# A graph layer's attention-weighted one-hot, made by the scalar engine in five scaled copies

## The diff under test

The product of `hot` and `a` leaves VectorE. ScalarE makes it instead, in the same turn as the sigmoid of that supertile and right behind it, as five activations `Copy` on 128x32 with the tile's column of `a` as scale. The semaphore `s_ahot` is now raised by ScalarE.

```diff
--- before.py
+++ after.py
@@ -654,6 +654,7 @@
             act.sem_inc(s_tabs, 1)
             act.sem_inc(s_r, START)
             act.sem_inc(s_a, START)
+            act.sem_inc(s_ahot, START)
             for s_ in (s_as, s_root, s_lhs, s_lht):
                 act.sem_inc(s_, 1)
 
@@ -730,6 +731,15 @@
                     act.wait_ge(s_log, done(l, s))
                     act.wait_ge(s_ahot, freed(l, s, 2))
                     act.activation(a[:, k % 2, :], logit[:, k % 2, :], ACT.Sigmoid, bias=ba2_c).then_inc(s_a, 1)
+
+                def hot_times_a(i, s, k):
+                    act.wait_ge(s_hot, done(l, s))
+                    act.wait_ge(s_sc, freed(l, s, 2))
+                    act.wait_ge(s_a, done(l, s))
+                    mark(act)
+                    for j in range(TILES):
+                        t = act.activation(ahot[:, k % 2, j, :], hot[:, k % 2, j, :], ACT.Copy, scale=a[:, k % 2, j:j + 1])
+                    t.then_inc(s_ahot, 1)
 
                 def indices(i, s, k):
                     n = k + AHEAD
@@ -788,7 +798,7 @@
                             act.dma_start(out[bass.ds(q * ROWS, ROWS)].rearrange("(b p) c -> p b c", p=P),
                                           tabs[:, u, 0:LB, 0:C]).then_inc(s_out[u], 16)
                     act.nop()
-                supertiles(act, [(0, take_r), (1, attention), (0, indices)],
+                supertiles(act, [(0, take_r), (1, attention), (1, hot_times_a), (0, indices)],
                            [(2, stage_acc), (3, load_x), (5, root), (7, stage_h), (9, take_hT), (11, store)],
                            next_indices)
 
@@ -943,7 +953,7 @@
 
             for s_ in (s_ln0, s_pp, s_bs, s_ua, s_ub, s_lt, s_clear, s_o):
                 dve.sem_inc(s_, 1)
-            for s_ in (s_pick, s_zsum, s_zw, s_log, s_hot, s_ahot, s_acc):
+            for s_ in (s_pick, s_zsum, s_zw, s_log, s_hot, s_acc):
                 dve.sem_inc(s_, START)
             for u in range(2):
                 dve.sem_inc(s_lw[u], 16)
@@ -1092,13 +1102,6 @@
                     dve.wait_ge(s_a, freed(l, s, 2))
                     dve.tensor_reduce(logit[:, k % 2, :], zw[:, :, :], axis=AX.X, op=ALU.add).then_inc(s_log, 1)
 
-                def hot_times_a(i, s, k):
-                    dve.wait_ge(s_a, done(l, s))
-                    dve.wait_ge(s_hot, done(l, s))
-                    dve.wait_ge(s_sc, freed(l, s, 2))
-                    dve.tensor_tensor(ahot[:, k % 2, :, :], hot[:, k % 2, :, :],
-                                      a[:, k % 2, :].unsqueeze(2).to_broadcast([P, TILES, WIN]), ALU.mult).then_inc(s_ahot, 1)
-
                 def add(i, s, k):
 
                     base = dve.value_load(base_i[0:1, bass.ds(s, 1)], min_val=0, max_val=N - 1)
@@ -1155,7 +1158,7 @@
                         dve.wait_ge(s_xg[u], v * 16 + (32 if isinstance(q, int) and q == LGROUPS - 1 else 16))
                         dve.tensor_tensor(tabs[:, u, 0:LB, 0:C], h_group(q), xg[:, u, :, :], ALU.add).then_inc(s_o, 1)
                     dve.nop()
-                supertiles(dve, [(0, window_pick), (1, z_sum), (1, edge_hot), (1, z_weighted), (2, hot_times_a),
+                supertiles(dve, [(0, window_pick), (1, z_sum), (1, edge_hot), (1, z_weighted),
                                  (1, logits), (3, add)], [(4, centre), (6, new_h), (10, results)])
 
 
```

## The program it belongs to

```python
for l in range(3):
    h_in = h
    hx = h @ W_node[l]
    ef = relu(edge_attr @ W_e1[l] + b_e1[l]) @ W_e2[l] + b_e2[l]
    xi, xj = hx[dst], hx[src]
    att_in = concatenate([xi, xj, edge_attr], axis=-1)
    a = sigmoid(relu(att_in @ Wa1[l] + ba1[l]) @ Wa2[l] + ba2[l])
    msg = a * (xj + ef)
    out = segment_sum(msg, dst, num_segments=n) + bias[l]
    out = layer_norm(out, ln_g[l], ln_b[l])
    h = (relu(out) if l < 2 else out) + h_in
```

## The kernel as it stood

| | |
|---|---|
| time, median of 3 runs | 12113.58 us (12111.79 to 12117.54) |
| profiled execution | 12115.33 us, span 12113.4 us |
| GpSimd (POOL) busy | 9080.7 us, 75% |
| TensorE (PE) busy | 5872.5 us, 48% |
| VectorE (DVE) busy | 5143.7 us, 42% |
| ScalarE (ACT) busy | 2415.1 us, 20% |
| product `ahot`, VectorE | 607.3 us, 1875 times, mean 324 ns |

### One profiled run, no edit

One profiled execution on the slowest core, in us unless ns is written; L12 is line 12 of the kernel. 1 busy time (PEld: TensorE's weight loads), 2 busy tenths in 40 slices (PEclk: granted clock), 3 DMA queues, 4 the chain that ended last, 5 costly groups with the idle time before them and its releaser, 6 DMA issues.

```text
span 12113.4 us, 176636 instructions
## 1 busy us (share of the span) xinstructions
PE 5872.5 (48%) x29601; PEld 5266.0 (43%) x29602; DVE 5143.7 (42%) x15464; ACT 2415.1 (20%) x6491; POOL 9080.7 (75%) x9460
## 2 busy tenths in 40 slices
PE   4444444444454444454445454444444444444444
PEld 4444444444444444444444444444444444444444
DVE  5344444444444434444444444443444444444444
ACT  2122222222222212222222222221111111111111
POOL 5777777777777677777777777767777777777777
DMA  5222333333332222222223322222222322322222
GB/s 164 77 80 80 80 80 80 80 80 80 79 80 80 75 77 79 80 80 80 79 80 80 80 80 80 80 76 77 78 78 78 79 79 79 79 79 79 79 79 73
DMA packets 783764, 980.95 MB, mean 81 GB/s; under 512 B 464824, under 2 KB 524346, under 8 KB 783353
## 3 DMA queue, kind: packets, MB, share of 16 engines
q0 software_dynamic: 300000, 615.00, 20.2%
q1 hardware_dynamic: 374124, 323.98, 9.0%
q10 hardware_dynamic: 109611, 41.70, 1.3%
HBM read 928.45 MB, written 51.36 MB: 81 GB/s over the span
## 4 chain that ended last, share of the span: by engine, by line
POOL 43%; issue 38%; DMA 8%; PE 5%; DVE 3%; POOLq 1%; DVEq 1%; ACT 1%; SPq 0%; ACTq 0%
POOL msg_all L592 43%; DMA msg_all<-gather_table,idx 8%; PE out_ps L842 4%; DVE ahot L1099 1%; DVE hot L1078 1%; POOLq L612 0%; ACT idx L693 0%; POOLq L319 0%; DVE logit L1093 0%; DVEq L1104 0%; SPq L443 0%; POOLq L611 0%; PE zr_ps L822 0%; DVE z L1073 0%; DVEq L1078 0%
## 5 line engine op out<-in xcount | busy, mean ns | idle before, releaser
L592 POOL DMA_INDIRECT msg_all<-gather_table,idx x9375 | 9003.7, 960 | 2907.4 <-issue 2726.7
L842 PE MATMUL out_ps<-ahot,msg_all 128*128 128x32 f32 x18750 | 4385.3, 403 | 5653.8 <-DVE ahot L1099 5643.8
L842 PEld LDWEIGHTS out_ps<-ahot,msg_all 128*128 128x128 f32 x18750 | 4139.7, 329 | 6139.9 <-issue 3179.9
L1073 DVE TENSOR_TENSOR z<-zr_ps,msg_all 128x320 f32<-128x320 f32 x1875 | 921.7, 492 | 5796.7 <-DMA msg_all<-gather_table,idx 5483.3
L727 ACT ACTIVATE msg_all<-zr_ps 128x320 f32<-128x320 f32 x1875 | 819.9, 437 | 3853.9 <-PE zr_ps L835 3853.8
L835 PE MATMUL zr_ps<-right,left_ring 117*128 117x128 bf16 x9375 | 1341.9, 309 | 438.3 <-DVE left_ring L1067 436.5
L732 ACT ACTIVATE a<-logit,cur 128x5 f32<-128x5 f32 x1875 | 560.5, 299 | 4973.6 <-DVE logit L1093 4779.1
L835 PEld LDWEIGHTS zr_ps<-right,left_ring 117*128 117x128 bf16 x9375 | 1126.8, 160 | 500.0 <-issue 488.5
L1086 DVE SCALAR_TENSOR_TENSOR zw<-z,cur 128x320 f32<-128x320 f32 x1875 | 908.9, 485 | 0.0
L1093 DVE TENSOR_REDUCE logit<-zw 128x5 f32<-128x320 f32 x1875 | 896.3, 478 | 0.1
L1067 DVE TENSOR_SCALAR left_ring<-rel_ring,pidx 96x640 bf16<-96x640 int16 x1875 | 758.6, 405 | 267.6 <-issue 166.4
(11 more groups left out here) (115 smaller groups left out, 1287.7 us busy)
## 6 DMA issues: line engine op xcount, KB each, us to landing
rel_ring<-dst_minus_base SPq DMA_DIRECT2D x936, 240.0 KB
msg_all<-gather_table,idx POOLq DMA_INDIRECT x9375
right<-p_table SPq DMA_DIRECT2D x1875, 12.0 KB
left_ring<-attr_parts SPq DMA_DIRECT2D x936, 22.5 KB
left_ring<-attr_parts SPq DMA_DIRECT2D x939, 7.5 KB
left_ring<-attr_parts SPq DMA_DIRECT2D x936, 15.0 KB
gather_table<-tabs ACTq DMA_DIRECT2D x98, 128.0 KB, 1.8
p_table<-pparts ACTq DMA_DIRECT2D x98, 96.0 KB, 2.0
```

The costliest lines, as they stand in the source:

```text
L592: pool.indirect_dma_start(out=msg[k][:, j, 0:2 * C], out_offset=None, in_=table, in_offset=bass.IndirectOffsetOnAxis(ap=idx[:, at, j:j + 1 ...
L842: t = pe.matmul(out_ps[:, par, 0:WIN], msg[k][:, j, C:3 * C], ahot[:, par, j, :], start=(j == 0), stop=(j == TILES - 1))
L1073: dve.tensor_tensor(z[:, :, :], z_part(k % 2), msg[k][:, :, 0:C], ALU.add).then_inc(s_zsum, 1)
```

## Measured

The kernel now needs 0.89% less time.

The kernel after takes 12006.71 us (12004.81 to 12009.45), against 12113.58 us before: ratio 0.9911, 95% interval 0.9899 to 0.9924, 107 us faster. The profiled execution took 12008.49 us, its span is 12006.5 us.

What follows compares the result with a forecast made beforehand. The prediction took GpSimd's gathers and the gaps ahead of them as the bound: 12,114 - 140 (product removed) + 30 (window pick sooner) = about 12,005 us, between 11,955 and 12,092; faster 0.82.

Steps and rivals of the forecast that it cites:

- The bound: GpSimd's 9,375 indirect gathers, busy 9,003.7 us, plus 2,907.4 us of gaps ahead of them make 11,911 of the 12,113 us span.
- ScalarE off the path: Five added copies per supertile cost ScalarE 1.5 us of a period of some 6.3 us, without affecting the time.
- The product's hold: VectorE's product of `hot` and `a` lengthens gathers by 0.075 us in each of 1,875 supertiles; removing it saves 140 us.
- What the pick gives back: VectorE's window pick starts some 0.3 us sooner in its turn and lengthens some gathers: 30 us allowed.
- the other side: Pick crosses a gather's start every supertile, holding it 0.15 us: 140 us added, about 12,255 us; slower given 0.06.
- The reduction costs nothing: VectorE's logit reduction takes the removed product's place in the turn and lengthens no gather: 0 us.

## Afterwards

### Why the prediction was right

**The main cause.** GpSimd's 9,375 gathers, issued back to back, set the time, and VectorE's product of one-hot and attention lengthened them. It was running at the start of 1,362 of them and made these 105.9 us longer than the median of 0.944 us. Without it the gathers' busy time fell from 9003.7 to 8895.2 us, by 108.5, with the same gaps (2907.4 and 2907.9 us), and the span by 106.9. With an idle two-input multiplication put back in the product's place, and all else as after the change, the kernel took 12110.17 us, 0.9997 of before.

**The bound: right.** The prediction took the gathers and their issue gaps, 11,911 us of 12,113, as the path. The gaps did not move and the change in the gathers is the change in the span.

**ScalarE off the path: right.** It was put at 1.5 us per supertile, from 0.30 us for the sigmoid. The five copies are 309 ns each and overlap to 1.17 us as a group; ScalarE went from 20% to 37% busy, and the gaps ahead of the gathers show nothing of it.

**The product's hold: right in kind, too large in size.** The term was 0.075 us in each of 1,875 supertiles, 140 us, on the ground that the product falls due in about the same place of every turn. It measured 105.9 us, 0.057 us a supertile: the place varies, only 1,362 products lay across a gather's start, and 1,053 gathers were long by over 0.01 us, on average 0.10. The prediction also took all gathers together to be 191 us long, from an undisturbed one of 0.94 us; against the median, 0.944, they were 154 us long.

The mechanism can be read off the trace of before by when the product began. In 447 cases it began 0.05 to 0.10 us ahead of the gather; it ended on average 0.244 us into it, and the gather was 0.116 us long beyond the median. In 331 cases it began 0.10 to 0.15 us ahead and ended 0.196 us into it, and the gather was 0.068 us long. In 208 cases it began up to 0.05 us behind the gather's start and ended 0.357 us into it, and the gather was not lengthened. Nor was it in 125 cases in which the product began less than 0.02 us ahead; there the product took 0.366 us in place of 0.318. Of the 939 that began 0.03 to 0.15 us ahead, every one lengthened its gather. So what counts is which of the two began first, with a lead of some 0.025 us for the product, and the price is the time from the gather's start to the end of the product, less about 0.13 us.

**What the pick gives back: wrong by its whole size.** The prediction allowed 30 us for the window pick, another instruction of VectorE that can lengthen a gather and now comes earlier in its turn. In the traces the pick adds 19.6 us before and 18.5 after: it falls across fewer starts (730 in place of 1,047) and holds each a little longer. Nor did the other side come, a pick across a gather's start in every supertile. `zw` took 4 us more, the normalisation 5 us less. The two errors, 34 us too much in the gain and 30 us too much given back, cancelled; that 12,005 us came so close to 12,006.71 is luck, since the terms were not that close.

**The reduction costs nothing: right.** 1,293 gathers start under the logit reduction after the change and none is long. An added reduction of 0.32 us in the product's place gave 12016.92 us, so VectorE's load as such is not the price.

**The move was not needed.** With the work left on VectorE and only the product put behind the logit reduction, the kernel before took 11967.02 us, 40 us less than with the change. There the gathers take 944 ns on average, 8852.4 us together. The change gained by taking the product away from the gathers' starts, not by sharing the load. Of the 40 us, the window pick, `zw` and the normalisation, which also lengthened gathers before and after the change, account for most: in this order of instructions they add 3.4 us in all, after the change 42.1.

The Trainium skill states this in "SBUF — State Buffer", section "SBUF: two separate sides": VectorE and GpSimd share a pair of ports as an exclusive lock, which a VectorE instruction takes when it has two SBUF inputs (against a GpSimd operation that reads SBUF) or runs in a two-port mode, and whichever starts first has it. The traces agree on the two-input instructions and, but for the lead of 0.025 us, on the order of starts; whether the pick, which has one input, ran in such a mode no run shows. The same page of the Trainium skill, section "A bandwidth-pool intuition that's wrong (but worth ruling out)", puts the end of a software DMA blocked by a `tensor_copy` at the end of VectorE's instruction plus some 115 ns. Here a held gather ends some 0.81 us behind the product's end (0.944 less 0.13): its end too is counted from the end of VectorE's instruction, but the time behind it is another. The section on the two sides in the Trainium skill also says that the loser is blocked for the whole instruction of the winner. The traces do not show that for VectorE: a product that began less than 0.02 us ahead of a gather of 0.94 us, or a multiplication that began together with one, took 0.35 to 0.37 us in place of 0.32.

### What to carry to other kernels

Where back-to-back indirect DMAs of GpSimd bound a kernel, compare the mean of a gather with its median (960 against 944 ns here) and look which VectorE instruction is running at the starts of the long ones. Before moving such an instruction to another engine, try to put a one-input instruction in its place in the turn: the order alone gave 148 us here, the move 107. Some 40 of the 148 came of other instructions of VectorE that also fell elsewhere, which was not foreseen. A wait's label that changes while its length stays at the issue gap is no change.

### What was not expected of the hardware

- The gather is open to this only at its start. In the kernel with the order swapped, the product runs from 0.52 to 0.84 us into a gather of 0.94 us without lengthening it, and before the change none of 208 gathers was lengthened by a product that began up to 0.05 us behind its start.
- The hold is not only the two-input instructions': the window pick (one tensor input, int16 in, bf16 out) begun 0.22 us ahead of a gather made it 0.98 us, while the reductions and `z`, with one of its inputs in PSUM, held none of 1,293 and 726 gathers. The pick needs a longer lead than the product: before the change it lengthened all of 238 gathers that it began 0.1 to 0.2 us ahead of, and none of 577 that it began 0 to 0.09 us ahead of by over 0.02 us. Which property of the pick does it was not tested.
- A neighbour's instruction can cost a whole engine's pace little by little: with the order swapped the mean of 9,375 gathers is their median, 944 ns. Before, they took 9003.7 - 8852.4 = 151 us more, under VectorE instructions of 0.3 to 0.5 us each.
